# Output projection of the quantised cross attention: from a stage of its own into the attention's last steps and the mixture's first

## The chip, the cores and the metric

The kernel runs on one core of a Trainium2 chip. A core has five engines with an instruction queue each: TensorE (PE in the profile; PEld is its weight load), VectorE (DVE), ScalarE (ACT), GpSimd (POOL) and SyncE (SP, which here only starts transfers). They meet at semaphores alone. The metric is the device time of one execution in microseconds; the kernel before takes 922.24 us, the median of three runs (921.21 to 922.51).

## The reference

Two decoder layers over x, four batches of 256 tokens of 256 features (eight tiles of 128 tokens), each part followed by a residual sum and a layer norm:

```python
x = layernorm(x + L0_attn(x))            # retention
x = layernorm(x + L0_xattn(x, ctx))      # quantised cross attention
x = layernorm(x + L0_ffn(x))             # mixture of experts, two rounds
x = layernorm(x + L1_attn(x))            # time mixing
x = layernorm(x + L1_xattn(x, ctx))
x = layernorm(x + L1_ffn(x))
```

The change lies between the second line's attention and the third line:

```python
attn = softmax(q @ k.T); attn = fq_unsigned(attn)    # 16 heads, 2048 memory tokens
out = attn @ v                                       # heads side by side: 256 features
return out @ Wp + bp                                 # the output projection
# then x = layernorm(x + that), and the mixture begins
gate = x @ Wg + bg; h = x @ Wup + bup; ...
```

## The kernel before

Each stage is a block of its own, with one list of instructions for each engine; at a block's end all engines meet at a barrier before the next one starts. Four blocks matter here.

**front** does the first layer's retention and prepares the cross attention (integer keys, values and queries). POOL has little to do in it: inverse roots (`group_rstd`, `ln_rstd`) and the residual sums.

**attend** is the cross attention. Its work unit u is one head (of 16) of one of the two token tiles of a batch, 32 units to a batch, four batches. In a unit PE makes the scores (two halves of 1024, `att_pS`), DVE takes them out of PSUM with their maximum (`take`), finds the unit's maximum and the bias of the exponent (`maximum`, `bias`), ACT takes the exponent into 8-bit integers (`exps`, `att_pr`), an SP transfer turns them in pairs (`att_pk`), POOL casts them to bf16 (`expand`, `att_pt`), and PE multiplies them with the values (`values`, 16 products into `att_pO`), seven units behind the scores (LV = 7). When the 16 heads of a tile are there, DVE divides by the sum (`finish`, which writes O). Batch 0 is written out, batches 1 to 3 are a loop on each engine; what is left behind the loop are the value products of the units 25 to 31 of the last batch, and the last `finish`.

**project_out** is the output projection, in four groups n of two tiles (one batch each). PE turns O (`turn`, four 128x128 transposes into `out_pT`), ACT copies it to SBUF, PE multiplies with wp (four products of 256 columns into `out_pY`; the profile counts two instructions for one float32 product), DVE adds it to the residual X (L1375) and takes the statistics of the norm (`Norm.stats`, L1474 and L1478), POOL makes the inverse root (`Norm.rsqrt`, L1486 and L1489), DVE norms X (`Norm.apply`, L1500). Ahead of that POOL adds the bias row bp to the whole of X (L1335).

**mixture** takes the tokens in two halves (CT = 4 tiles) and two rounds. It begins with a small transpose of bias rows (L1610, `moe_pG`), its copies, `turn_tokens(0)` (eight transposes, L1622), ACT's copy of them (`tokens_in`), `gates(0)` (L1631), `up(0, 0)` (L1640), and then goes through eight experts n: PE does `up` of the next one, `swish` (L1648) and `down` of the one before (L1663), ACT `h_in` and the tanh, DVE `hidden` (L1813, L1817) and `combine` (L1832); `gate` (L1785 to L1799) and `route` on DVE make the weights with which `combine` starts.

Of the kernel before, what the change touches and what calls it, by code (L numbers as in the profile page):

```python
# [20 lines left out]
P = 128  # L21
B, S, E = 4, 256, 256
T = B * S
# [73 lines left out]
def build(nc, d, out):  # L97
    with ExitStack() as whole:
# [11 lines left out]
            bcol=sb("bcol", [P, 32]),  # L110
        )
        moe = mixture_weights(d, g, sb, sem)
        with ExitStack() as attention:
            sb, sem = places(nc, attention)
            kv = dict(kT=sb("kT", [P, H // 2, B * MEM], BF16), qT=sb("qT", [P, H, T], BF16), V=sb("V", [P, 16, E], BF16),
                      sq=sb("sq_all", [P, NT, H]), wp=sb("wp", [P, EC, E]))
# [4 lines left out]
            sb, sem = places(nc, attention)  # L121
            kv["O"] = sb("O", [P, NT, E])
            attend(nc, g, kv, moe)
            project_out(nc, g, kv)
# [15 lines left out]
        "L1_attn_ln_gamma", "L1_attn_ln_beta", "L0_xattn_bk"]  # L140
# [8 lines left out]
def front(nc, d, g, kv, kvw, moe):  # L149
# [8 lines left out]
    with ctx:  # L158
# [182 lines left out]
        def _(pool):  # L341
# [33 lines left out]

            def ln_rstd(i):
# [714 lines left out]
def attend(nc, g, kv, moe):  # L1091
# [10 lines left out]
    with ctx:  # L1102
# [9 lines left out]
        kT, qT, V, O = kv["kT"], kv["qT"], kv["V"], kv["O"]  # L1112
# [8 lines left out]
        den = sb("den", [P, 2, H])  # L1121
        pS = pb("pS", [P, 2, HK])
        pO = pb("pO", [P, 2, 512])

# [7 lines left out]
        s_ex = sem("pairs_expanded")  # L1132
        s_pv = sem("values_summed")
        s_o = sem("tiles_stored")
        s_dve = sem("dve_chain")
        s_neg = sem("scales_negated")
        nc.clear_and_free_semaphores(g["used_semaphores"])
# [31 lines left out]
        def _(pool):  # L1169
# [14 lines left out]
            with pool.Fori(1, B) as i:  # L1184
                for u in range(U):
                    expand(i, u)

        @block.tensor
        def _(pe):
# [12 lines left out]
            def values(i, u, first=False):  # L1202
                c, h = u // H, u % H
                gu = U * i + u
                pe.wait_ge(s_ex, gu + 1)
# [17 lines left out]
            for u in range(U - LV, U):  # L1223
                values(B - 1, u)

        @block.vector
        def _(dve):
# [51 lines left out]
            bias(B - 1, U - 1)  # L1279
            finish(B - 1, 1)  # L1280
# [23 lines left out]

def project_out(nc, g, kv):

    ctx = ExitStack()
    with ctx:
        def sb(name, shape, dt=F32):
            return ctx.enter_context(nc.sbuf_tensor("out_" + name, shape, dt))  # L1310

        def pb(name, shape, dt=F32):
            return ctx.enter_context(nc.psum_tensor("out_" + name, shape, dt))

        def sem(name):
            return ctx.enter_context(nc.semaphore("out_" + name))

        X, ident, rows, wp, O = g["X"], g["ident"], g["rows"], kv["wp"], kv["O"]
        oT = sb("oT", [P, EC, T])
        pT = pb("pT", [P, 2, 512])  # L1320
        pY = pb("pY", [P, 4, 512])
        s_oTp = sem("oT_in_psum")
        s_oT = sem("oT_ready")
        s_y = sem("y_in_psum")
        s_xb = sem("residual_ready")
        s_dve = sem("dve_chain")
        norm = Norm(nc, g, sem)
        block = ctx.enter_context(nc.Block())
        NG = NT // 2
        G = [range(2 * n, 2 * n + 2) for n in range(NG)]  # L1330
        tile = lambda t: X[:, t, :]

        @block.gpsimd
        def _(pool):
            nc.gpsimd.tensor_tensor(out=X[:, :, :], in0=X[:, :, :], in1=row(rows, "L0_xattn_bp", NT),  # L1335
                                    op=ALU.add).then_inc(s_xb, 1)
            for n in range(NG):
                norm.rsqrt(pool, G[n])

        @block.tensor  # L1340
        def _(pe):
            def turn(n):
                if n >= 2:
                    pe.wait_ge(s_oT, n - 1)
                for t in range(2):
                    for c in range(EC):
                        last = nc.tensor.transpose(pT[:, n % 2, c * S + t * P:c * S + (t + 1) * P],
                                                   O[:, 2 * n + t, c * P:(c + 1) * P], ident[:, :])
                last.then_inc(s_oTp, 1)

            turn(0)
            for n in range(NG):
                if n + 1 < NG:
                    turn(n + 1)
                pe.wait_ge(s_oT, n + 1)
                for t in range(2):
                    for c in range(EC):
                        last = nc.tensor.matmul(pY[:, n, t * E:(t + 1) * E], oT[:, c, (2 * n + t) * P:(2 * n + t + 1) * P], wp[:, c, :],
                                                start=(c == 0), stop=(c == EC - 1))
                last.then_inc(s_y, 1)  # L1360

        @block.scalar
        def _(act):
            for n in range(NG):
                act.wait_ge(s_oTp, n + 1)
                nc.scalar.activation(oT[:, :, n * S:(n + 1) * S], pT[:, n % 2, :].rearrange("p (c s) -> p c s", c=EC), ACT.Copy).then_inc(s_oT, 1)

        @block.vector
        def _(dve):
            chain = Chain(dve, s_dve)  # L1370
            dve.wait_ge(s_xb, 1)
            for n in range(NG):
                dve.wait_ge(s_y, n + 1)
                y = X[:, 2 * n:2 * n + 2, :]
                chain(nc.vector.tensor_tensor(out=y, in0=pY[:, n, :].rearrange("p (t e) -> p t e", t=2), in1=y, op=ALU.add))  # L1375
                norm.stats(dve, G[n], tile)
                if n:
                    norm.apply(dve, G[n - 1], tile, tile)
            norm.apply(dve, G[NG - 1], tile, tile)
# [125 lines left out]
def mixture(nc, d, g, moe, mix, mem, ffn):  # L1505
# [10 lines left out]
    with ctx:  # L1516
# [10 lines left out]
        wup, wsw, wdn, bd, wg, bg = moe["wup"], moe["wsw"], moe["wdn"], moe["bd"], moe["wg"], moe["bg"]  # L1527
        tri = sb("tri", [P, NE, NE])
# [44 lines left out]
        s_twice = sem("x_doubled")  # L1573
        s_mwp = sem("mix_weights_in_psum")
        s_mw = sem("mix_weights_turned")
        s_dve = sem("dve_chain")
        norm = Norm(nc, g, sem)
        block = ctx.enter_context(nc.Block())
# [12 lines left out]
        def _(pool):  # L1591
# [6 lines left out]
                                    pattern=[[1, NE], [-1, NE]], channel_multiplier=0).then_inc(s_cst, 1)  # L1598

# [8 lines left out]
        def _(pe):  # L1608
# [4 lines left out]
            def turn_tokens(it):  # L1613
                ch = it % CH
                src = X
                if it >= CH:
# [8 lines left out]
            def gates(it):  # L1625
                pe.wait_ge(s_xT, it + 1)
                if it:
                    pe.wait_ge(s_wT, it)
# [21 lines left out]
            def down(it, n):  # L1650
# [5 lines left out]
                before = C7 * it + n  # L1656
                for b in range(2):
# [35 lines left out]
            turn_tokens(0)  # L1693
            gates(0)
            up(0, 0)
# [36 lines left out]
        def _(act):  # L1732
# [17 lines left out]
            tokens_in(0)  # L1750
            for it in range(NI):
# [25 lines left out]
        def _(dve):  # L1777
# [81 lines left out]
            STEPS = [[0, 0, 1, 1, 1, 1, 2, 2]] + [[1, 1, 1, 1, 1, 1, 2, 1]] * (NI - 2) + [[1] * 6 + [0, 0]]  # L1859
            rounded = 0  # L1860
# [546 lines left out]
```

## Time and profile before

| | us |
|---|---|
| median of three runs | 922.24 |
| the profiled execution | 922.26 |
| its span, first to last instruction | 920.1 |
| DVE busy in the span | 721.7 (78%) |
| PE busy in the span | 709.8 (77%) |
| ACT, POOL busy | 463.1, 324.4 |
| last O written, the end of attend (551.26 + 0.42) | 551.68 |
| first TensorE instruction of mixture | 567.72 |

All times in the rows are microseconds from the span's start, but the mean duration of one instruction, which is in ns. The clock is the share of TensorE's full speed that was granted: 0.5 is 1.2 GHz, 1.0 is 2.4 GHz.

### The profile page before, as it was taken

How to read it: one execution, taken by the hardware profiler on the slowest of the kernel's cores; microseconds unless marked ns; L12 is line 12 of the kernel's file. 1: busy time of each engine (PE TensorE's matmuls, PEld its weight loads, DVE VectorE, ACT ScalarE, POOL GpSimd, SP SyncE). 2: the span in 40 equal slices, each digit the busy share in tenths (PEclk: the TensorE clock that was granted, in tenths of full speed). 3: DMA queues.
4: the chain of work that ended last, by engine and by line, in shares of the span. 5: the costliest groups of instructions: out<-in, count | busy, mean ns of one | idle time of the engine just before them, and what ended most of it. 6: DMA issues, size and time to landing. Idle time of an engine off the chain costs nothing. (4 is left out here: it accounts for less than half of the span.)

```text
span 920.1 us, 14746 instructions
## 1 busy us (share of the span) xinstructions
PE 709.8 (77%) x4979; PEld 416.1 (45%) x4979; DVE 721.7 (78%) x1562; ACT 463.1 (50%) x538; POOL 324.4 (35%) x232
## 2 busy tenths in 40 slices
PE   5999998656777767677677757999999987949653
PEld 4677766542333333233233326565555553626312
DVE  2868779867999999899899953687685879646396
ACT  5233140546888888788888861323231321213471
POOL 4002302302777877677767773000000020210002
PEclk9999898787887897878788867899997988979786
DMA  7200003102555565555545552500000000000001
GB/s 202 72 25 1 1 1 88 27 1 43 107 105 103 104 110 103 98 102 105 104 92 103 103 93 100 187 1 0 1 0 1 0 1 1 0 1 0 1 0 46
DMA packets 153559, 51.37 MB, mean 56 GB/s; under 512 B 137662, under 2 KB 152602, under 8 KB 153498
## 3 DMA queue, kind: packets, MB, share of 16 engines
q1 hardware_dynamic: 152954, 50.11, 25.5%
q8 instruction: 29, 0.48, 0.2%
q10 hardware_dynamic: 544, 0.52, 0.2%
q14 instruction: 32, 0.26, 0.1%
HBM read 16.01 MB, written 1.05 MB: 19 GB/s over the span
## 5 line engine op out<-in xcount | busy, mean ns | idle before, releaser
L1238 DVE TENSOR_SCALAR_CACHE_REDUCE att_sc<-att_pS 128x1024 f32<-128x1024 f32 x256 | 310.1, 1216 | 5.1 <-ACT att_pr L1295 2.3
L1295 ACT ACTIVATE att_pr<-att_sc,att_nb,sq_all 128x2048 uint8<-128x2048 f32 x128 | 268.0, 2094 | 52.8 <-DVE att_nb L1250 52.8
L1176 POOL CAST att_pt<-att_pk 128x2048 bf16<-128x2048 uint8 x128 | 242.4, 1896 | 115.9 <-DMA att_pk<-att_pr 113.3
L1198 PE MATMUL att_pS<-kT,qT 128*128 128x512 bf16 x512 | 192.9, 467 | 94.3 <-DVE att_sc L1238 85.8
L1198 PEld LDWEIGHTS att_pS<-kT,qT 128*128 (+1 forms) x512 | 30.8, 101 | 183.6 <-issue 124.5
L1209 PEld LDWEIGHTS att_pO<-V,att_pt 128*128 128x128 bf16 x2048 | 75.7, 101 | 53.5 <-issue 27.5
L1486 POOL TENSOR_SCALAR rstd<-mv 128x2 f32<-128x2 f32 (+1 forms) x26 | 6.3, 243 | 259.4 <-DVE mv L1478 259.4
L1209 PE MATMUL att_pO<-V,att_pt 128*128 128x16 bf16 x2048 | 73.5, 172 | 8.7 <-POOL att_pt L1176 8.7
L1744 ACT ACTIVATE moe_h<-moe_pU,bcol 128x512 f32<-128x512 f32 x32 | 22.0, 688 | 98.9 <-PE moe_pU L1640 98.9
L1640 PE MATMUL moe_pU<-moe_xT,wup 128*128 128x512 f32 x128 | 64.2, 628 | 0.0
L1813 DVE SCALAR_TENSOR_TENSOR moe_az<-moe_pZ,bcol,moe_h 128x512 f32<-128x512 f32 x32 | 24.0, 749 | 30.7 <-ACT moe_tz L1760 30.5
L1663 PE MATMUL moe_pE<-wdn,moe_hh 128*128 128x256 f32 x192 | 45.8, 381 | 2.4 <-DVE moe_xt L1832 2.4
L1663 PEld LDWEIGHTS moe_pE<-wdn,moe_hh 128*128 128x128 f32 x192 | 35.9, 190 | 19.5 <-issue 13.6
L454 ACT ACTIVATE fr_oF<-fr_pA 128x256 f32<-128x256 f32 x16 | 6.2, 386 | 62.3 <-PE fr_pA L585 62.3
L843 DVE TENSOR_TENSOR fr_ret<-fr_pS,qT 128x768 f32<-128x768 f32 x32 | 30.6, 956 | 8.0 <-PE fr_pS L570 6.9
L1640 PEld LDWEIGHTS moe_pU<-moe_xT,wup 128*128 128x128 f32 x128 | 25.3, 203 | 22.3 <-issue 21.3
L371 POOL TENSOR_SCALAR fr_vs<-fr_vs 128x32 f32<-128x32 f32 x4 | 1.2, 311 | 92.9 <-DVE fr_vs L876 92.9
L1832 DVE SCALAR_TENSOR_TENSOR moe_xt<-moe_pE,moe_w,moe_xt 128x256 f32<-128x256 f32 x80 | 33.1, 476 | 0.5
L1648 PE MATMUL moe_pZ<-moe_h,wsw 128*128 128x512 f32 x64 | 33.2, 601 | 0.0
L1760 ACT ACTIVATE moe_tz<-moe_pZ,moe_bswh 128x512 f32<-128x512 f32 x32 | 22.0, 687 | 18.7 <-PE moe_pZ L1648 18.7
L585 PE MATMUL fr_pA<-fr_ret,fr_vext 128*32 128x128 f32 x384 | 28.8, 288 | 1.1 <-DVE fr_ret L843 1.1
L572 PE MATMUL fr_pS<-fr_qs,fr_ks 32*128 32x256 f32 x128 | 24.0, 452 | 3.8 <-DVE fr_vext L834 3.2
(302 smaller groups left out, 1210.8 us busy)
## 6 DMA issues: line engine op xcount, KB each, us to landing
wdn<-in_ctx SPq DMA_DIRECT2D x4, 512.0 KB, 4.3
att_pk<-att_pr SPq DMA_TRANSPOSE x128, 3.1
ffn_wf<-in_L_ffn_w_gating SPq DMA_DIRECT2D x2, 1024.0 KB, 6.0
mem<-in_ctx SPq DMA_DIRECT2D x4, 512.0 KB, 9.3
ffn_wf<-in_L_ffn_w_linear SPq DMA_DIRECT2D x1, 1024.0 KB, 9.5
out<-X SPq DMA_DIRECT2D x4, 256.0 KB, 2.1
X<-in_x SPq DMA_DIRECT2D x1, 768.0 KB, 8.5
wup<-in_L_ffn_Wup SPq DMA_DIRECT2D x2, 384.0 KB
```

What stands on the lines that cost most here:

```text
L572: last = nc.tensor.matmul(pS[:, 2 * (p % 2) + b, 0:S], k[:, 0:P], q, start=True, stop=True)
L585: last = nc.tensor.matmul(pF[o, min(part, 1), :], vext[:, part // 2, h, :], r, start=(part < 2), stop=(part != 1))
L843: nc.vector.tensor_tensor(out=ret[:, p % 2, :, :], in0=pS[:, 2 * (p % 2):2 * (p % 2) + 2, 0:S + P], in1=D[:, h:h + 3:2, :], op=ALU.mult).t ...
L1176: nc.gpsimd.tensor_copy(pt[:, r, :].rearrange("p (j b q) -> p j b q", b=2, q=P), pk[:, r, :, :].bitcast(U8).rearrange("p j (q b) -> p j b ...
L1198: last = nc.tensor.matmul(pS[:, half, n * 512:(n + 1) * 512], qT[:, h, bass.ds((2 * i + c) * P, P)], kT[:, h // 2, k0:k0 + 512], start=Tru ...
L1209: last = nc.tensor.matmul(pO[:, c, h * HD:(h + 1) * HD], pt[:, u % R, k * P:(k + 1) * P], V[:, k, h * HD:(h + 1) * HD], start=(k == 0), st ...
L1238: nc.vector.tensor_scalar(sc[:, r, half * HK:(half + 1) * HK], pS[:, half, :], 1.0, None, ALU.mult, ALU.max, accum_out=mx[:, r, half:half ...
L1295: nc.scalar.activation(pr[:, r, :], sc[:, r, :], ACT.Exp, bias=nb[:, r:r + 1], scale=sq[:, bass.ds(gu, 1)], accum_out=den[:, c, h:h + 1]). ...
L1640: last = nc.tensor.matmul(pU[:, k % 2, :], wup[:, c, n, :], xT[:, it % 2, c, :], start=(c == 0), stop=(c == EC - 1))
L1648: nc.tensor.matmul(pZ[:, :], wsw[:, min(n, N), :], h0[:, k % 3, :], start=True, stop=True).then_inc(s_z, 1)
L1663: last = nc.tensor.matmul(o, hh[:, k % 4, t * P:(t + 1) * P], wdn[:, n, :], start=True, stop=True)
L1832: ins = nc.vector.scalar_tensor_tensor(out=x, in0=o, scalar=w[:, it % 2, t, n:n + 1], in1=x if n else X[:, ch * CT + t, :], op0=ALU.mult, ...
```

## The change

The block project_out is gone. Its four groups of two tiles now lie in three places.

In **attend**, behind the loop, PE does `turn` and `project` of the groups 0, 1 and 2 between the last seven value products. DVE copies the turned O to SBUF (ACT did it before), adds the products to X, takes the statistics of the groups 0 and 1 and norms them. POOL's last batch is written out behind its loop: its unit 30 (BY_SCALAR) is cast by ACT instead, and in its place POOL makes the two inverse roots, ahead of the cast of unit 31. The projection's PSUM is that of the scores, once all are taken.

In **mixture**, group 3 is turned behind `turn_tokens(0)`, copied by ACT, and projected behind `up(0, 0)`; `gates(0)` comes behind it. DVE adds group 3 to X, takes the statistics of the tiles 4 to 7 at once, and norms them behind the first `hidden`; `gate(0)` comes behind that.

In **front**, POOL adds bp to X in four pieces of two tiles, each when PE has read the tile for the queries: two behind the third `group_rstd`, two at the end. O now lies in the first eight rows of the bias rows (no longer needed by then), so that its instructions name `rows`; one bias row changed its place for that. wp is kept for the whole kernel.

PE, from the end of the attention's loop to the mixture's first `swish`. `att_pO` are the value products (16 for a unit), `out_pT` and `out_pY` the turned O and its projection. Before:

```order
L1221 COMPARE_AND_BRANCH
L1209 MATMUL att_pO<-V,att_pt 128x16 x112
L1102 UNCONDITIONAL_BRANCH
L1340 UNCONDITIONAL_BRANCH
L1347 MATMUL out_pT<-ident,O 128x128 x8
L1358 MATMUL out_pY<-wp,out_oT 128x256 x4
L1347 MATMUL out_pT<-ident,O 128x128 x4
L1358 MATMUL out_pY<-wp,out_oT 128x256 x4
L1347 MATMUL out_pT<-ident,O 128x128 x4
L1358 MATMUL out_pY<-wp,out_oT 128x256 x8
```

The same place now, with `att_pT` for the turned O and `att_pS` (once the scores') for the projection:

```order
L1249 COMPARE_AND_BRANCH
L1258 MATMUL att_pT<-ident,rows 128x128 x4
L1237 MATMUL att_pO<-V,att_pt 128x16 x16
L1258 MATMUL att_pT<-ident,rows 128x128 x4
L1237 MATMUL att_pO<-V,att_pt 128x16 x16
L1268 MATMUL att_pS<-wp,att_oT 128x256 x4
L1258 MATMUL att_pT<-ident,rows 128x128 x4
L1237 MATMUL att_pO<-V,att_pt 128x16 x16
L1268 MATMUL att_pS<-wp,att_oT 128x256 x8
L1237 MATMUL att_pO<-V,att_pt 128x16 x64
```

Three turns and three projections have moved ahead of the last four value products (x64).

POOL's end of attend, now (before, its loop held all 32 casts of the last batch):

```order
L1206 COMPARE_AND_BRANCH
L1198 CAST att_pt<-att_pk 128x2048 x30
L1497 TENSOR_SCALAR rstd<-mv 128x2
L1500 TENSOR_TENSOR rstd<-rstd,neghalf 128x2
L1497 TENSOR_SCALAR rstd<-mv 128x2
L1500 TENSOR_TENSOR rstd<-rstd,neghalf 128x2
L1198 CAST att_pt<-att_pk 128x2048
```

One cast is gone to ACT, and the last one stands behind two inverse roots, which wait for DVE's statistics.

DVE at the start of mixture, before; `moe_gl` to `moe_rank` are `gate`, `moe_az` and `moe_hh` are `hidden`:

```order
L1785 TENSOR_TENSOR moe_gl<-moe_pG,bg 128x32
L1789 TENSOR_REDUCE moe_gm<-moe_gl 128x4
L1790 TENSOR_TENSOR moe_cmp_gt<-moe_gl 128x256
L1791 TENSOR_TENSOR moe_cmp_eq<-moe_gl 128x256
L1792 TENSOR_TENSOR moe_ge<-moe_gl,moe_gm 128x32
L1795 TENSOR_TENSOR moe_cmp_eq<-moe_cmp_eq,moe_tri 128x256
L1797 TENSOR_TENSOR moe_cmp_gt<-moe_cmp_gt,moe_cmp_eq 128x256
L1798 TENSOR_REDUCE moe_rank<-moe_cmp_gt 128x32
L1799 TENSOR_SCALAR moe_rank<-moe_rank 128x32
L1813 SCALAR_TENSOR_TENSOR moe_az<-moe_pZ,bcol,moe_h 128x512
L1817 SCALAR_TENSOR_TENSOR moe_hh<-moe_tz,moe_az 128x512
```

Now, up to the first instruction of the same `gate`:

```order
L1899 TENSOR_TENSOR X<-moe_pE,X 128x512
L1485 BN_STATS stats<-X 128x6 x4
L1489 BN_AGGR mv<-stats 128x2 x4
L1850 SCALAR_TENSOR_TENSOR moe_az<-moe_pZ,bcol,moe_h 128x512
L1854 SCALAR_TENSOR_TENSOR moe_hh<-moe_tz,moe_az 128x512
L1511 TENSOR_SCALAR X<-X,mv,rstd 128x256 x4
L1822 TENSOR_TENSOR moe_gl<-moe_pG,bg 128x32
```

The add and the statistics stand ahead of the first `hidden`, and the norm and the whole of `gate` have come between it and the second.

The diff, cut to what the above speaks of:

```diff
@@ front, gpsimd
+            def biased(i):
+
+                pool.wait_ge(s_xqp, i + 1)
+                nc.gpsimd.tensor_tensor(out=X[:, 2 * i:2 * i + 2, :], in0=X[:, 2 * i:2 * i + 2, :],
+                                        in1=row(rows, "L0_xattn_bp", 2), op=ALU.add)
...
                 group_rstd(i)
+                if i + 2 == B:
+                    biased(0)
+                    biased(1)
...
                     ln_rstd(i)
+                    biased(2)
+                    biased(3)
@@ attend, gpsimd
-            with pool.Fori(1, B) as i:
+            with pool.Fori(1, B - 1) as i:
                 for u in range(U):
                     expand(i, u)
+            for u in range(U):
+                if u != BY_SCALAR:
+                    expand(B - 1, u)
+                if u == BY_SCALAR:
+                    for tiles in G:
+                        norm.rsqrt(pool, tiles)
@@ attend, tensor
+            def turn(n):
+                pe.wait_ge(s_o, 2 * n + 2)
...
+            def project(n):
+
+                if n == 0:
+                    pe.wait_ge(s_mx, 2 * U * B)
+                pe.wait_ge(s_oT, n + 1)
...
+            turn(0)
+            values(B - 1, U - 7)
+            turn(1)
+            values(B - 1, U - 6)
+            project(0)
+            turn(2)
+            values(B - 1, U - 5)
+            project(1)
+            project(2)
+            values(B - 1, U - 4)
+            values(B - 1, U - 3)
+            values(B - 1, U - 2, ready=(s_exa, 1))
+            values(B - 1, U - 1, ready=(s_ex, U * B - 1))
@@ attend, vector
+            def turned(n):
+                dve.wait_ge(s_oTp, n + 1)
+                if n >= 2:
+                    dve.wait_ge(s_y, n - 1)
+                nc.vector.tensor_copy(oT[:, n % 2, :], pT[:, n % 2, :]).then_inc(s_oT, 1)
+
+            def added(n):
+                dve.wait_ge(s_y, n + 1)
...
+            turned(0)
+            turned(1)
+            added(0)
+            turned(2)
+            norm.stats(dve, G[0], tile)
+            added(1)
+            norm.stats(dve, G[1], tile)
+            added(2)
+            for tiles in G:
+                norm.apply(dve, tiles, tile, tile)
             finish(B - 1, 1)
@@ attend, scalar
+            u, r = BY_SCALAR, BY_SCALAR % R
+            act.wait_ge(s_tr[r], 16 * uses(B - 1, u) + 16)
+            act.wait_ge(s_pv, U * (B - 1) + u - R + 1)
+            nc.scalar.activation(pt[:, r, :].rearrange("p (j b q) -> p j b q", b=2, q=P),
+                                 pk[:, r, :, :].bitcast(U8).rearrange("p j (q b) -> p j b q", b=2), ACT.Copy).then_inc(s_exa, 1)
...
-def project_out(nc, g, kv):
...
@@ mixture, tensor
             turn_tokens(0)
+            for t in range(2):
+                for c in range(EC):
+                    last = nc.tensor.transpose(pE[:, 0, c * 2 * P + t * P:c * 2 * P + (t + 1) * P], O[:, LT[t], c * P:(c + 1) * P], ident[:, :])
+            last.then_inc(s_oTp, 1)
+            pe.wait_ge(s_xT, 1)
+            up(0, 0)
+            pe.wait_ge(s_oT, 1)
+            for t in range(2):
+                for c in range(EC):
+                    last = nc.tensor.matmul(pE[:, 1, t * E:(t + 1) * E], oT[:, c, t * P:(t + 1) * P], wp[:, c, :], start=(c == 0), stop=(c == EC - 1))
+            last.then_inc(s_y, 1)
             gates(0)
-            up(0, 0)
@@ mixture, vector
+                    if it == n == 0:
+                        entry.apply(dve, range(CT, NT), lambda t: X[:, t, :], lambda t: X[:, t, :], done=s_xn)
+                        gate(0)
```

## Rows read from the trace of the kernel before

**Rows 1.** Window of the projection: us; PE, PEld, DVE, ACT, POOL busy; clock; transfers.

```profile
552.00:568.00 16.00, 11.22 (x49) 9.29 (x49) 9.18 (x28) 2.39 (x4) 8.77 (x13) 0.82 0.00 0
```

**Rows 2.** The transfers that turn units 30 and 31, by source line.

```profile
L1160 SPq DMA_TRANSPOSE att_pk<-att_pr x2: 1232/1232/1232, 543.0 to 545.0; - x2
...
DMA to landing us min/median/max: 3.0/3.0/3.0
```

**Rows 3.** POOL's timeline from 540: start, duration, instruction, idle before.

```profile
542.66 5.57 POOL L1176 CAST att_pt<-att_pk 128x2048 bf16<-128x2048 uint8 x3 [1.91 <-DMA att_pk<-att_pr]
548.38 1.90 POOL L1176 CAST att_pt<-att_pk 128x2048 bf16<-128x2048 uint8 x1 [0.15 <-issue]
552.00 4.52 POOL L1335 TENSOR_TENSOR X<-X,rows 128x2048 f32<-128x2048 f32 x1 [1.72 <-SPq L1308]
...
560.96 0.28 POOL L1486 TENSOR_SCALAR rstd<-mv 128x2 f32<-128x2 f32 x1 [1.07 <-DVE mv L1478]
561.33 0.74 POOL L1489 TENSOR_TENSOR rstd<-rstd,neghalf 128x2 f32<-128x2 f32 x1
```

**Rows 4.** PE's timeline from 540.

```profile
552.01 1.94 PE L1347 MATMUL out_pT<-ident,O 128*128 128x128 f32 x8 [1.08 <-PEq L1102]
553.78 3.12 PE L1358 MATMUL out_pY<-wp,out_oT 128*128 128x256 f32 x8
...
557.18 1.89 PE L1358 MATMUL out_pY<-wp,out_oT 128*128 128x256 f32 x8
```

**Rows 5.** DVE's timeline from 540.

```profile
540.59 0.21 DVE L1250 TENSOR_SCALAR att_nb<-att_mx,att_nsq 128x1 f32<-128x1 f32 x1
...
551.26 0.42 DVE L1258 TENSOR_TENSOR O<-att_pO,att_den 128x256 f32<-128x256 f32 x1
557.01 0.69 DVE L1375 TENSOR_TENSOR X<-out_pY,X 128x512 f32<-128x512 f32 x1 [5.33 <-PE out_pY L1358]
...
558.52 0.25 DVE L1478 BATCH_NORM_AGGREGATE mv<-stats 128x2 f32<-128x6 f32 x2
...
566.67 0.74 DVE L1500 TENSOR_SCALAR X<-X,mv,rstd 128x256 f32<-128x256 f32 x2 [0.61 <-POOL rstd L1489]
```

**Rows 6.** ACT's timeline from 540.

```profile
542.70 2.08 ACT L1295 ACTIVATE att_pr<-att_sc,att_nb,sq_all 128x2048 uint8<-128x2048 f32 x1
```

**Rows 7.** Windows of 1 us; the granted clock stands behind POOL.

```profile
542.00:543.00 1.00, 0.00 (x0) 0.00 (x0) 0.00 (x0) 1.00 (x3) 0.34 (x1) 0.72 1.08 202
...
556.00:557.00 1.00, 1.00 (x7) 0.80 (x6) 0.00 (x0) 0.00 (x0) 0.52 (x1) 0.95 0.00 0
...
580.00:581.00 1.00, 1.00 (x4) 0.47 (x3) 0.00 (x0) 0.00 (x0) 0.00 (x0) 1.00 1.08 363
```

**Rows 8.** PE's timeline, the start of mixture.

```profile
567.72 0.27 PE L1610 MATMUL moe_pG<-ident,brow 22*128 22x22 f32 x1 [4.75 <-PEq L1308]
...
571.41 3.58 PE L1631 MATMUL moe_pG<-wg,moe_xT 128*128 128x8 f32 x16 [1.18 <-ACT moe_xT L1748]
574.85 6.23 PE L1640 MATMUL moe_pU<-moe_xT,wup 128*128 128x512 f32 x8
580.91 1.02 PE L1648 MATMUL moe_pZ<-moe_h,wsw 128*128 128x512 f32 x2
```

**Rows 9.** DVE's timeline, the start of mixture.

```profile
575.13 0.19 DVE L1785 TENSOR_TENSOR moe_gl<-moe_pG,bg 128x32 f32<-128x32 f32 x1 [7.72 <-PE moe_pG L1631]
...
577.73 0.18 DVE L1799 TENSOR_SCALAR moe_rank<-moe_rank 128x32 f32<-128x32 f32 x1
582.77 0.75 DVE L1813 SCALAR_TENSOR_TENSOR moe_az<-moe_pZ,bcol,moe_h 128x512 f32<-128x512 f32 x1 [4.87 <-ACT moe_tz L1760]
...
586.31 0.69 DVE L1817 SCALAR_TENSOR_TENSOR moe_hh<-moe_tz,moe_az 128x512 f32<-128x512 f32 x1
...
587.79 1.66 DVE L1832 SCALAR_TENSOR_TENSOR moe_xt<-moe_pE,moe_w,X 128x256 f32<-128x256 f32 x4
```

**Rows 10.** The end of front, DVE's timeline.

```profile
202.19 0.69 DVE L975 TENSOR_TENSOR fr_qf<-fr_pS,rows 128x512 f32<-128x512 f32 x1 [7.26 <-PE fr_pS L695]
```

More of the change, by code:

```diff
@@ L110, in build @@
             bcol=sb("bcol", [P, 32]),
+            wp=sb("wp", [P, EC, E]),
         )
+        g["O"] = g["rows"][:, 0:NT, :]
         moe = mixture_weights(d, g, sb, sem)
@@ L1136, in attend @@
         s_neg = sem("scales_negated")
+        s_oTp = sem("oT_in_psum")
+        s_oT = sem("oT_ready")
+        s_y = sem("y_in_psum")
+        norm = Norm(nc, g, sem)
+        G = [range(2 * n, 2 * n + 2) for n in range(2)]
+        tile = lambda t: X[:, t, :]
+        pY = lambda n: pS[:, n // 2, (n % 2) * 512:(n % 2 + 1) * 512]
+        BY_SCALAR = U - 2
         nc.clear_and_free_semaphores(g["used_semaphores"])
@@ L1302, in _ @@
                     exps(i, u)
-def project_out(nc, g, kv):
[L1307 to L1379, printed above, removed]
@@ L1527, in mixture @@
         wup, wsw, wdn, bd, wg, bg = moe["wup"], moe["wsw"], moe["wdn"], moe["bd"], moe["wg"], moe["bg"]
+        O, wp = g["O"], g["wp"]
+        LT = range(NT - 2, NT)
+        oT = sb("oT", [P, EC, 2 * P])
         tri = sb("tri", [P, NE, NE])
@@ L1573, in mixture @@
         s_twice = sem("x_doubled")
+        s_oTp = sem("oT_in_psum")
+        s_oT = sem("oT_ready")
+        s_y = sem("y_in_psum")
+        s_ya = sem("y_added")
+        s_xn = sem("last_tokens_normed")
         s_mwp = sem("mix_weights_in_psum")
@@ L1598, in _ @@
                                     pattern=[[1, NE], [-1, NE]], channel_multiplier=0).then_inc(s_cst, 1)
+            entry.rsqrt(pool, range(CT, NT))
             for ch in range(CH):
@@ L1656, in down @@
                 before = C7 * it + n
+                if before == 0:
+                    pe.wait_ge(s_ya, 1)
                 for b in range(2):
@@ L1693, in _ @@
             turn_tokens(0)
+            for t in range(2):
+                for c in range(EC):
+                    last = nc.tensor.transpose(pE[:, 0, c * 2 * P + t * P:c * 2 * P + (t + 1) * P], O[:, LT[t], c * P:(c + 1) * P], ident[:, :])
+            last.then_inc(s_oTp, 1)
+            pe.wait_ge(s_xT, 1)
+            up(0, 0)
+            pe.wait_ge(s_oT, 1)
+            for t in range(2):
+                for c in range(EC):
+                    last = nc.tensor.matmul(pE[:, 1, t * E:(t + 1) * E], oT[:, c, t * P:(t + 1) * P], wp[:, c, :], start=(c == 0), stop=(c == EC - 1))
+            last.then_inc(s_y, 1)
             gates(0)
-            up(0, 0)
             for it in range(NI):
@@ L1750, in _ @@
             tokens_in(0)
+            act.wait_ge(s_oTp, 1)
+            nc.scalar.activation(oT.rearrange("p c n -> p (c n)"), pE[:, 0, :], ACT.Copy).then_inc(s_oT, 1)
             for it in range(NI):
@@ L1859, in _ @@
             STEPS = [[0, 0, 1, 1, 1, 1, 2, 2]] + [[1, 1, 1, 1, 1, 1, 2, 1]] * (NI - 2) + [[1] * 6 + [0, 0]]
+            dve.wait_ge(s_y, 1)
+            x = X[:, LT[0]:LT[-1] + 1, :]
+            nc.vector.tensor_tensor(out=x, in0=pE[:, 1, :].rearrange("p (t e) -> p t e", t=2), in1=x, op=ALU.add).then_inc(s_ya, 1)
+            dve.wait_ge(s_ya, 1)
+            entry.stats(dve, range(CT, NT), lambda t: X[:, t, :])
             rounded = 0
-            gate(0)
             for it in range(NI):
```

31 lines of the change are left out of this document (20 added, 11 removed).

## The prediction

> **What bounds the kernel now.** I read the page first, then the busy time of one window, then each engine's timeline on both sides of the block project_out, and the clock in windows of 1 us. The page's chain of waits ends in the last stage and says nothing of this place, so the critical path here is put together by hand. In the projection's 16 us no engine is full: PE is busy 11.22 us, DVE 9.18, POOL 8.77, ACT 2.39 [rows 1]. They wait for each other: PE turns O from 552.01 [rows 4], DVE gets its first sum at 557.01 after 5.33 us of waiting and ends its last norm at 566.67 + 0.74 = 567.41 [rows 5]. The stretch before has the opposite trouble: DVE makes the last bias at 540.80 and is idle until it divides the last tile, written at 551.68 [rows 5]; there the end is set by the chain of the last unit alone. Its exponent starts at 542.70 and takes 2.08 [rows 6], its transfer starts at 545.0 and lands 3.0 later [rows 2], POOL casts it from 548.38 for 1.90 [rows 3], and value products and division follow. The start of mixture has slack on DVE: 7.72 us idle before `gate` and 4.87 before the first `hidden` [rows 9], while PE works at 1.2 GHz, since the clock is back at 2.4 GHz only in the window 580 to 581 [rows 7]. So the change pours work from a stretch in which everything waits into two stretches with holes.
>
> **The change, part by part.** All times are set against the profiled execution, 922.26 us (span 920.1, 2.16 around it); the median of the runs is 922.24, so nothing has to be scaled.
>
> *What goes.* From the last O at 551.68 [rows 5] to PE's first instruction of mixture at 567.72 [rows 8] are 16.04 us. In them lie two barriers: O ends at 551.68 and the next block starts at 552.00 [rows 3], the last norm ends at 567.41 and the next starts at 567.72, some 0.31 each. One stays: 15.73 us go.
>
> *The tail of attend.* Can the new work be done before the last value products? I lay it out at 2.4 GHz. DVE is free at 540.80 [rows 5]. Its copy of 512 columns out of PSUM has no row; the nearest is the sum of 512 columns, 0.69 [rows 5]; a copy reads one operand less, so from 0.3 (half of it) to 0.69, and I take 0.69. PE projects group 0 from 541.5 for 1.89 [rows 4] to 543.4; DVE adds until 544.1 and copies group 2 until 544.85. PE turns group 2 (four transposes, about 0.6, as a quarter of 1.94 at half the speed is 0.49 with a start-up), multiplies unit 27 and projects group 1 from 544.2 to 546.1. DVE adds until 546.85. The statistics of two tiles lie between the end of a sum, 557.70, and 558.77: 1.07 [rows 5], so POOL can start the second root at 547.95. The root is 0.28 and 0.74, in all from 560.96 to 562.07: 1.11 [rows 3]. POOL comes to the cast of unit 31 at 549.1, not 548.38: this is the wait that takes the removed one's place. Queued behind it on POOL is that cast alone, and for it wait PE's last value products and DVE's last division. Price: 549.1 less 548.38, **+0.75**. Below it goes to 0 when DVE's steps are shorter, since the cast can't start before its pairs land, 545.0 + 3.0 = 548.0 [rows 2]; above, the clock decides (rival 2). The other moved steps are covered: PE has projected group 2 at 548.0 and needs about 0.6 for each of the units 28 to 30, until 549.8 at most, before unit 31 at 551.1; DVE's third sum and four norms (0.69 and two times 0.74 [rows 5]) end near 550.1, while it waits for 551.7.
>
> *Unit 30 on ACT.* Its pairs land at 543.0 + 3.0 = 546.0 [rows 2]; ACT has been free since 544.9. No row shows such a cast on ACT: the nearest are 2.08 for an exponent of as many elements [rows 6] and POOL's own 1.90 [rows 3]; as the bytes are read in steps of two I bound it by 1.9 and twice 2.08, and take 2.08. It then ends at 548.4, with 4.2 at 550.5; PE asks for it at 549.3 and would still be done before unit 31. So it costs nothing, and it also gains nothing by itself: unit 31's cast at 548.38 came 0.15 behind unit 30's, which ended at 548.23 (542.66 + 5.57 [rows 3]), but its own pairs had landed only at 548.0.
>
> *The start of mixture.* Before, PE comes to the first `swish` 580.91 - 567.72 = 13.19 after its first instruction. Now, with the same zero: PE goes on when ACT has copied the tokens, at 571.41, +3.69 [rows 8]; the four added transposes lie beside that copy. Then come `up`, the projection, `gates`, `up`. At 2.4 GHz: two `up` are 3.66 (of the 6.23 in the row 5.15 lie before 580.0, at half the speed, and 1.08 behind [rows 7, 8]), the projection 1.75 (1.89 less the start-up [rows 4]), `gates` half of 3.44 (571.41 to 574.85 [rows 8]), 1.72: 7.1 in all. When does the clock rise? In project_out PE had worked almost without a break since 552.01 when it got 2.4 GHz, early in the window 556 to 557 [rows 4, 7]. I let it rise as far into the work here, where the turns begin 0.54 after the zero: at +4.65; by then 0.5 of the 7.1 is done, and `swish` starts at +4.65 + 6.65 = +11.3, 1.9 earlier than before. DVE gives that back: from `swish` to the first `combine` were 587.79 - 580.91 = 6.88 [rows 8, 9]; now between them stand 1.86 until `hidden`, 0.75 and 0.69, two times 0.74 for four norms, `gate` with 2.78 (575.13 to 577.91), another 1.44 of `hidden`, and 0.8 of `route` (587.00, the end of `hidden`, to 587.79 [rows 9]): 9.8. `combine` comes at +21.1, and before it came at 587.79 - 567.72 = +20.07. Price **+1.0**. The sum, the statistics and the root of group 3 lie beside `gates` and `up`, in DVE's hole. Bounds: +0.5 when the clock rises with the turns, +2.5 when it rises 3 us later than I take it.
>
> *POOL in front.* Four adds of 512 columns instead of one of 2048 with 4.52 [rows 3], some 1.2 each. The last waits for the last turn of X and lies in DVE's 7.26 idle before 202.19 [rows 10]; the others lie where POOL idles and DVE works. I take **0**, with POOL's idle time and DVE's waits as the cover, and 4.8 if there is none (rival 3).
>
> Sum: -15.73 + 0.75 + 1.0 + 0 = **-14.0**, so 922.26 - 14.0 = **908.3 us**.
>
> **The rivals.**
>
> 1. *The tail costs nothing.* DVE's steps are shorter or POOL's root earlier, and the pairs of unit 31 land last as before; and the clock is up sooner in mixture. For it: the margin missed is 0.7. Against: eight steps in a row have to be shorter. 908.3 - 0.75 - 0.5 = 907.1 us.
>
> 2. *PE is at 1.2 GHz in the tail.* For it: before, the clock fell in the window 542 to 543, when PE had done little but a few value products [rows 7]. Against: PE is now at work there. If it falls and stays low, a projection is 3.12 [rows 4] and a turn 0.97: group 0 is projected at 544.2, group 1 at 548.9, its root is there at 551.75, unit 31 is cast at 553.7, and O is written at 555.1, where the forecast has 552.4: 911.0 us. If it comes back after a few us, about 1.1 is lost: 909.4 us.
>
> 3. *The adds in front hold up DVE.* Before, the add stood where DVE waited anyway [rows 1, 3]. If a POOL add and a DVE instruction exclude each other, each add can cost up to its 1.2: 908.3 + 4.8 = 913.1 us. Against: of the four, one lies in DVE's idle time [rows 10], and front has waits that swallow some. The Trainium skill's page "SBUF — State Buffer", section "Who interferes with whom", states such a rule: a VectorE instruction with two SBUF operands contends with a GpSimd instruction that reads SBUF, and whichever is second waits for the whole of the first. No run here shows it yet.
>
> 4. *Slower: the cast on ACT is slow.* Reading bytes in steps of two and writing bf16 is a form that the trace doesn't have for ACT. The place is the value products of unit 30, behind which those of unit 31, the last division and the barrier wait. It decides from the point where it ends later than 550.5, and eats the whole gain when it ends at 564.5, with 18.2 us for 2048 elements: nine times the row's 2.08 [rows 6]. At 20 us the kernel takes 908.3 + 15.8 = 924.1 us. Against: POOL does the same in 1.90.
>
> **How the numbers follow.** Forecast, 907.4 to 909.4: 0.50. Rival 1: 0.17. Rival 2: 0.24. Rival 3: 0.06. Rival 4: 0.03. The range of 906.5 to 911.6 leaves out rival 4, most of 3 and the far end of 1. About 0.2% (1.8 us) is what a measurement of this kernel can tell from no change. Every case but the fourth is faster by more: 0.96 with a remainder for what I did not see; within 0.2%: 0.01; slower: 0.03.
>
> **What would show it.** In the profile after: the cast of unit 31 some 0.7 behind the landing of its pairs, with a DVE statistic as what POOL waited for; the projections in the tail at 1.9 each; the last O near 552.4 and PE's first instruction of mixture near 552.7; `swish` 11 to 12 us behind that, the first `combine` 20.5 to 22; ACT's cast near 2.1; front's end where it was. I am wrong if the tail's projections take 3.1, if front's DVE work is later by over 1 us, or if attend's loop itself moves.

## The result, and the profile after

The changed kernel takes 912.84 us (median of 4 runs, 907.46 to 914.72) against 922.34 (4 runs, 921.21 to 922.51) of the kernel before: ratio 0.9891 [0.9858, 0.9924]. The forecast was 908.3 us, with a range of 906.5 to 911.6. The direction was right; the time lies 1.2 us above the range, and the runs spread over 7 us, which nothing in the forecast allowed for. The profiled execution took 912.64 us (span 910.9). A run more than 1.5% above the fastest of its kernel is left out of comparisons; only one variant below has such runs.

**The tail of attend.** POOL's timeline in the tail, after (start, duration, instruction, and in brackets the idle time before it with what ended it):

```profile
551.83 0.22 POOL L1497 TENSOR_SCALAR rstd<-mv 128x2 f32<-128x2 f32 x1 [1.03 <-DVE mv L1489]
552.13 0.75 POOL L1500 TENSOR_TENSOR rstd<-rstd,neghalf 128x2 f32<-128x2 f32 x1
553.25 1.99 POOL L1198 CAST att_pt<-att_pk 128x2048 bf16<-128x2048 uint8 x1 [0.36 <-DMA att_pk<-att_pr]
```

The second root waits 1.03 us for a DVE statistic, as forecast, and ends at 552.88. But the cast of unit 31 does not start then. It waits for its pairs, which landed 3.0 us after their issue before [rows 2], and now need 4.2. These are the answers on the last transfer and on what the DMA queues moved while it ran:

```profile
L1182 SPq DMA_TRANSPOSE att_pk<-att_pr x1: 1232/1232/1232, 548.8 to 548.8; - x1
...
DMA to landing us min/median/max: 4.2/4.2/4.2
```

```profile
q1 hardware_dynamic: 1408, 0.34, 82.9%
q8 instruction: 1, 0.02, 2.2%
```

The second line, of the kind `instruction`, is a load of the kernel's code, one packet. Before, no such load lies between 545 and 548. DVE, ACT and PE in the tail:

```profile
544.37 0.21 DVE L1310 TENSOR_SCALAR att_nb<-att_mx,att_nsq 128x1 f32<-128x1 f32 x1
...
551.71 0.69 DVE L1350 TENSOR_TENSOR X<-att_pS,X 128x512 f32<-128x512 f32 x1
552.43 2.95 DVE L1511 TENSOR_SCALAR X<-X,mv,rstd 128x256 f32<-128x256 f32 x4
...
556.18 0.42 DVE L1318 TENSOR_TENSOR rows<-att_pO,att_den 128x256 f32<-128x256 f32 x1
```

```profile
549.80 1.91 ACT L1389 ACTIVATE att_pt<-att_pk 128x2048 bf16<-128x2048 uint8 x1 [1.14 <-DMA att_pk<-att_pr]
```

```profile
545.33 1.96 PE L1268 MATMUL att_pS<-wp,att_oT 128*128 128x256 f32 x8 [1.30 <-DVE att_oT L1345]
...
547.97 3.70 PE L1268 MATMUL att_pS<-wp,att_oT 128*128 128x256 f32 x16
551.51 1.35 PE L1237 MATMUL att_pO<-V,att_pt 128*128 128x16 bf16 x48
555.30 0.56 PE L1237 MATMUL att_pO<-V,att_pt 128*128 128x16 bf16 x16 [2.44 <-POOL att_pt L1198]
556.93 0.21 PE L1631 MATMUL moe_pG<-ident,brow 22*128 22x22 f32 x1 [1.07 <-PEq L1112]
```

From the last bias to the last write of O are 556.60 - 544.37 = 12.23 us, before 551.68 - 540.59 = 11.09 [rows 5]: +1.14, where +0.75 was forecast. From there to PE's first instruction of mixture are 0.33, before 16.04: the block is gone at its forecast price.

**The start of mixture.** PE's and DVE's timelines:

```profile
567.65 1.02 PE L1671 MATMUL moe_pZ<-moe_h,wsw 128*128 128x512 f32 x2
```

```profile
570.82 1.38 DVE L1511 TENSOR_SCALAR X<-X,mv,rstd 128x256 f32<-128x256 f32 x4
572.11 0.18 DVE L1822 TENSOR_TENSOR moe_gl<-moe_pG,bg 128x32 f32<-128x32 f32 x1
...
577.18 1.66 DVE L1869 SCALAR_TENSOR_TENSOR moe_xt<-moe_pE,moe_w,X 128x256 f32<-128x256 f32 x4
```

`swish` comes 10.72 us after PE's first instruction (forecast 11.3, before 13.19 [rows 8]), the first `combine` 20.25 (forecast 21.1, before 20.07 [rows 9]): +0.18 for +1.0.

**The front.** It ends 3.3 us later than before [rows 10]; the forecast had no change. DVE's and POOL's timelines, after:

```profile
156.70 0.96 DVE L853 TENSOR_TENSOR fr_ret<-fr_pS,qT 128x768 f32<-128x768 f32 x1 [1.27 <-PE fr_pS L580]
157.58 0.67 DVE L919 TENSOR_REDUCE fr_qmax<-fr_qf 128x32 f32<-128x512 f32 x1
158.28 0.77 DVE L920 TENSOR_SCALAR fr_qmax<-fr_qmax 128x32 f32<-128x32 f32 x1
...
192.83 0.97 DVE L920 TENSOR_SCALAR fr_qmax<-fr_qmax 128x32 f32<-128x32 f32 x1
...
205.52 0.69 DVE L985 TENSOR_TENSOR fr_qf<-fr_pS,rows 128x512 f32<-128x512 f32 x1 [7.27 <-PE fr_pS L705]
```

```profile
156.52 2.50 POOL L378 TENSOR_TENSOR X<-X,rows 128x512 f32<-128x512 f32 x2
...
192.49 1.27 POOL L378 TENSOR_TENSOR X<-X,rows 128x512 f32<-128x512 f32 x1
```

The row at 158.28 ends at 159.05, POOL's second add at 159.02; the row at 192.83 ends at 193.80, POOL's third add at 193.76. The same instruction takes 0.18 where no add runs, in the trace of before:

```profile
155.74 0.18 DVE L910 TENSOR_SCALAR fr_qmax<-fr_qmax 128x32 f32<-128x32 f32 x1
...
190.30 0.18 DVE L910 TENSOR_SCALAR fr_qmax<-fr_qmax 128x32 f32<-128x32 f32 x1
```

DVE was held until POOL had finished. The fourth add lies in DVE's idle time, as forecast.

**A boundary in mixture.** The distance between the two traces stays near -10.6 us from the start of mixture until 649. There PE's clock falls, which before it does one iteration later. Mixture has four iterations (two halves of the tokens, two rounds) and so three boundaries between them; the fall is at the second after and at the third before. After, PE at the second boundary:

```profile
646.57 0.69 PE L1690 MATMUL moe_pE<-bd,moe_wT 8*128 8x256 f32 x2 [1.14 <-DVE moe_hh L1854]
...
649.41 1.05 PE L1692 MATMUL moe_pE<-wdn,moe_hh 128*128 128x256 f32 x2
...
656.56 3.42 PE L1663 MATMUL moe_pU<-moe_xT,wup 128*128 128x512 f32 x4
```

And the granted clock there in windows of 1 us (window, length, PE busy, clock, transfers):

```profile
648.00:649.00 1.00, 1.00 (x5) 1.00 0.00 0
649.00:650.00 1.00, 1.00 (x4) 0.71 0.00 0
655.00:656.00 1.00, 1.00 (x3) 0.50 0.00 0
660.00:661.00 1.00, 1.00 (x3) 1.00 0.00 0
```

0.50 is 1.2 GHz, 1.00 is 2.4. Ahead of the fall PE ran `gates` (products of 8 columns), `swish` and `up`, waited 1.14 us, and ran products with 8 rows among others. The fall costs 4.9 us: the distance between the traces goes from -10.62 to -5.74. The one of before, 702.9 to 713.1, costs the same and takes the distance back to -10.62. In these two executions they cancel.

### The profile page after: what moved, and what is told of

Its sections match the earlier page's. It is cut to its first block and busy times, and to the rows that moved or that the text cites. A ratio compares the mean times of both kernels' runs of the same rounds, so it can differ in the third digit from the quotient of the medians.

```text
span 910.9 us, 14656 instructions
## 1 busy us (share of the span) xinstructions
PE 701.0 (77%) x4937; PEld 415.0 (46%) x4979; DVE 726.8 (80%) x1565; ACT 463.1 (51%) x536; POOL 321.7 (35%) x232
## 5 line engine op out<-in xcount | busy, mean ns | idle before, releaser
L1226 PE MATMUL att_pS<-kT,qT 128*128 128x512 bf16 x470 | 182.6, 471 | 101.9 <-DVE att_sc L1298 91.1
L1497 POOL TENSOR_SCALAR rstd<-mv 128x2 f32<-128x2 f32 (+2 forms) x25 | 6.0, 238 | 265.8 <-DVE mv L1489 265.7
L1663 PE MATMUL moe_pU<-moe_xT,wup 128*128 128x512 f32 x128 | 61.9, 607 | 0.3 <-ACT moe_xT L1783 0.3
```

The source lines that it names most:

```text
L1226: last = nc.tensor.matmul(pS[:, half, n * 512:(n + 1) * 512], qT[:, h, bass.ds((2 * i + c) * P, P)], kT[:, h // 2, k0:k0 + 512], start=Tru ...
L1663: last = nc.tensor.matmul(pU[:, k % 2, :], wup[:, c, n, :], xT[:, it % 2, c, :], start=(c == 0), stop=(c == EC - 1))
```

## The experiments

What was open after the first look: what the front's 3.3 us are, why the last cast waits for its pairs, and whether the runs' spread comes from the boundaries in mixture.

**The changed kernel again**, unaltered.

> The changed kernel unaltered, for a second profile and more times. Theory (the adds in front cost 2.6 us, and the clock falls at a boundary between two iterations of mixture at a place that differs from execution to execution): the end of front is again about 3 us later than in the profile of before, of which 2.6 lie at the adds; the cast of a norm's TENSOR_SCALAR beside the third add takes again about 0.97 us; the time lies between 907 and 915 us, and the stretch at half clock near 649 to 660 us may lie elsewhere. Rival (the front's delay is chance of one execution): the end of front lies within 1 us of the profile of before.

It took 911.65 us (907.79 to 916.57, 6 runs). The profiled execution is the one of 907.79, and it has no fall at a boundary:

```profile
646.50 0.69 PE L1690 MATMUL moe_pE<-bd,moe_wT 8*128 8x256 f32 x2 [1.14 <-DVE moe_hh L1854]
...
649.35 0.59 PE L1692 MATMUL moe_pE<-wdn,moe_hh 128*128 128x256 f32 x2
...
653.15 1.88 PE L1663 MATMUL moe_pU<-moe_xT,wup 128*128 128x512 f32 x4
```

The same work as in the last rows, with the same wait of 1.14 ahead of it, at the same time to 0.07 us, and four `up` products in 1.88 instead of 3.42. The two traces stand level at 583 (-0.06 us) and 4.95 apart at 661: their whole difference is this one fall. Front ends 1.15 us later than before, not 3: the other 2.2 of the first profile belong to that execution, in which 0.9 of them had come by 20 us and the stretch at half clock near 150 was 10.2 us long, and 6.8 here and in before. The adds show the same two holds as above, DVE ending with POOL's adds (158.10 beside 158.07, 191.63 beside 191.60); this time a copy was held too:

```profile
156.13 0.74 DVE L923 COPY sq_all<-fr_qmax 128x32 f32<-128x32 f32 x1
156.91 1.19 DVE L925 TENSOR_SCALAR fr_qrec<-fr_qrec 128x32 f32<-128x32 f32 x1
```

I expected 2.6 for the adds. DVE is 0.22 ahead of before just ahead of them and 1.15 behind at the end of front: 1.4, with like clocks.

**One add in attend for the four in front:**

```
-            def biased(i):                      # and its four calls in front
+            nc.gpsimd.tensor_tensor(out=X[:, :, :], ... ).then_inc(s_xb, 1)   # attend, POOL, first
...
+            dve.wait_ge(s_xb, 1)               # attend, DVE, ahead of its first sum
```

> The four adds in front are replaced by one of 2048 columns on POOL at the start of attend, where POOL has nothing to do for some 12 us. Theory (the adds hold up DVE in front): about 2.6 us less than the changed kernel, some 910 us against 912.7, and the end of front is within 0.7 us of the profile of before; the add in attend may hold up DVE there in turn, by up to its 4.5. Rival (front's delay has another cause): no change within 0.5 us, and the end of front stays some 3 us behind before.

908.62 us (907.56 to 909.66, 4 runs); front ends 1.13 us later than before and 2.19 earlier than in the changed kernel. Part of the theory holds; but of the 2.19, 1.03 had come by 19.5 us, before any add. The stretch at half clock near 150 is 10.2 us long in both traces, so the other 1.16 are what the adds cost there. This profile has no fall at a boundary, and the first one of the changed kernel has, so the price of the adds is not to be read from the times.

**The adds in front alone, in the kernel before:**

> The kernel before with one part of the change alone: the four adds of 512 columns in front in place of the one of 2048 in the output projection. Theory (adds in front cost 2.6): slower than before by 2.6 us, 924.9, front ends near 204.8 instead of 202.2, and nothing is gained in the projection, where the add lay beside a wait. Rival (no cost, as predicted): 922.3 us and front's end within 0.7 us of before.

922.86 us (12 runs) against 922.07 (23 runs): 1.0006 [0.9996, 1.0016]. The 2.6 us are refuted, since the interval ends at 1.5; 1.2 and 1.4 lie within it, and so does 0. Front's end is 2.8 us behind, with the long half-clock stretch near 150 again.

**The cast ahead of the second root:**

```
-                    for tiles in G:
-                        norm.rsqrt(pool, tiles)
+                    norm.rsqrt(pool, G[0])
+            norm.rsqrt(pool, G[1])          # behind the last cast; DVE's second norms behind finish()
```

> The changed kernel with POOL's cast of unit 31 ahead of the second inverse root, and the norms of the second group behind the last division. Theory (the root makes the cast late, the predicted +0.75 that measured +1.14): the cast starts within 0.4 us of the landing of its pairs, the last value products end 0.7 to 1.1 us earlier, and the two norms behind the division take back some 0.7 of it before the barrier, so the time gains 0 to 0.5. Rival (something else sets the cast): it starts as late behind the last bias as in the changed kernel, 7.6 us.

A miss. The cast waits 2.67 us for its pairs with nothing ahead of it and starts 9.1 us behind the last bias, where the changed kernel has 8.9; the transfer lands 4.4 behind its issue. So with a landing that late it is not the root that holds the cast. And the times spread: seven runs lie between 907.87 and 920.01 us, the other five between 922.80 and 927.31. The profiled execution is one of those five, 927.16; its clock falls at all three boundaries, from 609, 656 and 704.

**A filler at each boundary.** One matmul of 512 columns whose product nobody reads, into a PSUM tile that is free there:

```
                 up(it + 1, 0)
+                nc.tensor.matmul(pX[:, 0, :], wup[:, 0, 0, :], xT[:, (it + 1) % 2, 0, :], start=True, stop=True)
                 down(it, N)
```

> The changed kernel with one matmul more at each of the three boundaries between iterations of mixture, 512 columns whose product nobody reads, where PE waits 0.58 us for DVE between up and down. Theory (the spread of 907 to 917 comes from the TensorE clock: in some executions it falls at such a boundary, where PE has done products of 8 columns and 8 rows, and each fall costs 4 to 5 us): the stretches at half clock near the boundaries go or become rarer, and the times lie closer together, at 907 to 909. Rival (the spread has another cause, or the clock falls whatever PE does there): the spread of 907 to 917 stays, and each execution is up to 1 us longer.

906.77 us (903.11 to 908.24, 5 runs), 0.9827 [0.9809, 0.9845] of before: the lowest median of all versions, below both kernels. But its profiled execution, 908.24, is no faster than the one of the unaltered change that has no fall, 907.79. The three runs of 903 to 907 have a mean granted clock of 0.88, the other two 0.867; they left no trace, so part of the low median can lie elsewhere than at the boundaries. In the profile there is no fall at a boundary; the clock in windows over the three:

```profile
596.00:612.00 16.00, 16.00 (x63) 1.00 0.01 2
640.00:656.00 16.00, 15.71 (x62) 1.00 0.01 2
680.00:700.00 20.00, 20.00 (x76) 1.00 0.00 0
```

> The same with three such matmuls at each boundary, some 1.4 us of work where 0.58 are free. Theory (clock): if one is too little, three keep the clock up at all three boundaries; the times lie together at 907 to 911, the 0.9 us that do not fit being paid up to three times. Rival (other cause): 907 to 917 as before, plus up to 2.7.

911.87 us (910.6 to 913.33, 5 runs). The spread goes as well, and the matmuls that do not fit into the wait are paid for: this trace loses 4.85 us on that with one between 580 and 694.

> The variant with the cast ahead of the second root, which ran from 907.9 to 927.3 with four stretches at half clock in mixture in its profile (from 609, 656, 704 and 748), with one matmul more at each boundary. Theory (clock): the falls from 609, 656 and 704 go, and the times come down to 907 to 911. Rival (other cause): 908 to 927 again.

909.69 us (907.65 to 909.98, 4 runs): a spread of 12 us, 20 with the five high runs, becomes 2. That is the clearest verdict on the clock: nothing else differs, and the two profiles part by 4.9 us at each of the three boundaries. The windows over the boundaries of the variant without the filler had been:

```profile
606.00:622.00 16.00, 15.42 (x34) 0.68 0.00 1
652.00:670.00 18.00, 16.86 (x37) 0.72 0.01 1
700.00:717.00 17.00, 16.26 (x36) 0.70 0.00 1
```

> The kernel before with one such matmul at each boundary. Its profile has one fall of the clock at the second boundary, 702.9 to 713.1, worth some 4.8 us. Theory (clock): about 917.5 where the fall goes, against 922.1. Rival: 922 to 923, no change beyond the matmul's own time.

921.12 us (917.65 to 924.93, 12 runs), 0.9991 [0.9976, 1.0007]: not the 917.5 expected. In its profile the boundaries are free of falls, and the 4.85 us of the fall of before are won; it lies at the third boundary, not at the second as I had written (5.07 us behind the trace of before ahead of it, 0.22 behind it). But this execution, of 923.36 us, had lost 3.7 by the end of front, where nothing is changed against before, and 1.4 more until the third boundary. So front too differs between executions, by as much as in the first profile of the changed kernel, and in the time of before the filler's gain is not shown. With the filler in both, the medians differ by 921.12 - 906.77 = 14.35 us, give or take some 2 us by the two intervals.

Of the six profiles without a filler (three boundaries each), 5 of 18 boundaries have a fall, three of them in the one execution of 927.16; of the seven with one, none of 21.

**The code load moved.** In the thirteen traces the last transfer falls into two groups: it lands 3.7 to 4.6 us behind its issue where a load on queue q8 starts 0.9 to 1.3 us behind the issue (eight traces), and 3.0 or 3.1 where none does (five). The attention's other transfers say the same. Of all 1664 in the thirteen traces, 1017 have no load of code between 1.6 us before their issue and 3.0 behind it, and they land 3.0 to 3.2 behind the issue; 27 have one on q8, and no other, that starts 0.8 to 1.6 behind it, and land after 3.6 to 5.0; where such a load starts 2.4 or more behind (71), they land after 3.0 to 3.2. The kernel before has a late one too, for unit 28 (issue 538.1, landing 4.3 behind), where nothing is changed. In two of the five PE's order was changed so that PE should come to that point in its code later (both with the filler):

```
             turn(2)
-            values(B - 1, U - 5)
             project(1)
             project(2)
+            values(B - 1, U - 5)
```

> The changed kernel with the one matmul at each boundary of mixture (fill1_after, 906.8 us), and in the tail of attend PE projects groups 1 and 2 ahead of the value products of unit 27. Theory (the last transfer of pairs lands 4.2 to 4.4 us after its issue, not 3.0, because a load of 16 KB of code, queue q8, comes 1 us behind the issue, and it comes when PE gets to a certain instruction): PE gets there about 1.7 us later, the load starts at about 2.8 us behind the issue instead of 1.0, the transfer lands 3.0 to 3.4 behind its issue, and the cast of unit 31 starts some 0.9 us earlier (then behind the second root): about 906. Rival (the transfer is late because of what DVE or ACT do beside it): it lands 4.2 to 4.4 behind its issue again, and the time is that of fill1_after.

The transfer lands 3.0 behind its issue at 547.4, and the load starts at 549.9. On the last transfer, and POOL's timeline:

```profile
L1182 SPq DMA_TRANSPOSE att_pk<-att_pr x1: 1232/1232/1232, 547.4 to 547.4; - x1
...
DMA to landing us min/median/max: 3.0/3.0/3.0
```

```profile
549.96 0.22 POOL L1497 TENSOR_SCALAR rstd<-mv 128x2 f32<-128x2 f32 x1 [0.22 <-DVE mv L1489]
550.27 0.71 POOL L1500 TENSOR_TENSOR rstd<-rstd,neghalf 128x2 f32<-128x2 f32 x1
550.94 2.03 POOL L1198 CAST att_pt<-att_pk 128x2048 bf16<-128x2048 uint8 x1
```

Now the cast has no wait in front of it but the root: it starts as the root ends, 0.5 us after the landing. From the last bias to the last write of O are 11.46 us, +0.37 on before, where the changed kernel has +1.14 and +1.50 in its two profiles. The time, 908.03 us (907.13 to 910.18, 5 runs), does not show the gain against 906.77, which was measured beside other runs; whether it is kept to the end is open.

> The same with POOL's cast of unit 31 ahead of the second root and the second group's norms behind the last division. Theory (code load): the cast starts within 0.4 us of the landing at 3.0 to 3.4 behind the issue, the last tile of O is written 1.2 us earlier than in the changed kernel, and the two norms behind it take 0.7 back: about 906.2. Rival: the landing is 4.4 behind its issue, and the time is 0.4 longer than with the filler alone.

The transfer lands 3.0 behind its issue here too. On the last transfer, and POOL's and PE's timelines:

```profile
L1182 SPq DMA_TRANSPOSE att_pk<-att_pr x1: 1232/1232/1232, 550.1 to 550.1; - x1
...
DMA to landing us min/median/max: 3.0/3.0/3.0
```

```profile
553.42 2.00 POOL L1198 CAST att_pt<-att_pk 128x2048 bf16<-128x2048 uint8 x1 [1.31 <-PE att_pO L1237]
```

```profile
552.33 1.75 PE L1237 MATMUL att_pO<-V,att_pt 128*128 128x16 bf16 x64
```

The cast starts 0.3 us after the landing at 553.1, as the theory had it. The profile puts its wait down to PE: the cast needs the buffer that unit 27's products read, and these now stand behind two projections. But they are the first quarter of the PE row and end by about 552.8, ahead of the landing, so it is the landing that the cast waits for. From the last bias to the last write of O are 11.11 us, +0.02 on before: with the load and the root out of the way the last O is as early as before. The norms behind the division take 0.6 back (0.95 from the last O to PE's first instruction of mixture, instead of 0.33). The time does not show this gain: 908.81 us (905.87 to 910.08, 5 runs).

> The filler at each boundary of mixture, and one add of 2048 columns on POOL at the start of attend in place of the four adds in front. Theory (among executions with the same clock in front the adds cost 1.2 us): 905.6 against 906.8 of the filler alone, front ends 1.2 us earlier, and the add in attend costs nothing. Rival (nothing gained): 906.8, because attend's DVE gives it back beside the larger add.

907.97 us (901.67 to 909.33, 6 runs) against 906.77: no gain to be seen. The last transfer takes 4.6 us here, with a load at 547.2, 1.2 behind its issue. So for the adds in front only the traces speak, 1.2 us against the run without them and 1.4 in the second profile; the times neither show nor exclude it.

## Why the prediction was wrong, step by step

Two steps failed. The sum was made against one execution and had no term for the clock behind the first `combine`; there a fall at a boundary of mixture, 4.9 us, parts, as far as the profiles show, the executions above the range from those within it. And the adds of POOL in front were put at 0, with waits as the cover; they hold DVE, and some 1.2 us of that stay. The moved work itself came close to its price: -15.71 + 1.14 + 0.18 = -14.39 in the first profile, for -14.0.

- *What goes, 15.73.* Right: 16.04 - 0.33 = 15.71.
- *The tail, +0.75.* The mechanism is there: the second root ends 552.88 - 544.37 = 8.51 us behind the last bias, and forecast were 549.1 - 540.59 = 8.51. What I took for granted was the landing at 3.0 behind the issue. It came at 4.2, a little after the root, and made it +1.14. With the load elsewhere the root alone sets the start of the cast (the run with the projections first, +0.37), and with the root behind the cast as well the last O comes at +0.02. That the load causes the late landing is shown by moving it with PE's order, and by the other transfers of the attention, late with a load 0.8 to 1.6 us behind their issue and at 3.0 to 3.2 with no load at all; which engine's code it is was not tested.
- *The start of mixture, +1.0.* Too high, +0.18: the clock rose 3.1 to 4.1 us after PE's first instruction (the second row below), a little sooner than assumed (4.65), and from `swish` to `combine` were 9.53 us, not 9.8. In the second profile it is +0.45.
- *POOL in front, 0.* Wrong, and the step that fails by its mechanism: rival 3 is real. The adds that lie beside DVE's work hold an instruction of DVE until they end; some 1.2 us of the 4.8 remain at the end of front (1.16 against the run without the adds, 1.4 in the second profile). The held instructions are a copy and TENSOR_SCALARs with one SBUF operand, and a reduction and a product with PSUM beside the same adds ran at full speed (0.67 and 0.96 us). The sentence of the Trainium skill quoted under rival 3 is on instructions with two SBUF operands. The Trainium skill's page "SBUF — State Buffer", section "Who interferes with whom", names copies and tensor_scalar among those that can take both ports, and the rows agree with it.
- *Rivals.* 1 and 4 did not come (ACT's cast took 1.91 us). 2 did not: PE was at 2.4 GHz through the whole tail:

```profile
544.00:557.00 13.00, 8.19 (x111) 7.25 (x109) 10.01 (x25) 6.28 (x7) 8.24 (x11) 1.00 0.50 72
...
560.00:561.00 1.00, 0.68 (x3) 0.33 (x2) 0.00 (x0) 0.99 (x2) 0.00 (x0) 0.67 1.04 430
```

- *What no step had: the clock in mixture.* The sum was made against one execution, in which the clock falls once in mixture, and took everything behind the first `combine` as unchanged. It isn't: executions of the changed kernel have a fall at a boundary or none, at 4.9 us, and the ten times of the unaltered change stand in two groups, 907.5 to 909.0 (4 runs) and 912.6 to 916.6 (6 runs). The only profile of the low group has no fall, and the filler removes the high group. That each run of the high group has one is inferred.
- *The sum.* In the first profile: -15.71 + 1.14 + 0.18, and 3.75 at the first scores of attend (about 1 of it the adds, the rest differs between executions), make -10.6 in mixture; the two falls cancel; 1.4 more is lost in the stages behind mixture, where stretches at half clock are longer (not studied). That is -9.2 of the span. The low group's agreement with 908.3 is partly luck: no fall (-4.9) against front, tail and later stages. With the filler in both kernels the change is worth 14.35 us, give or take 2; forecast were 14.0. That supports the size of the sum, not each of its terms.

## What to carry to other kernels

Before a change is priced against one profile, look at the TensorE clock in the whole of it, also far behind the change: a stage in which the clock falls in one execution and not in the next can give or take more than the change's smaller terms, and a single useless matmul in a wait can be worth more than an edit. Work moved onto POOL beside DVE is not free where DVE copies or scales at that moment. A transfer on the critical path can be late because code is loaded beside it, so a latency read from one trace need not hold for another order of instructions.

## What the runs showed of the hardware that I had not expected

- The same four norms take 2.95 us beside POOL's cast of 1.99 and 1.38 without it; POOL's cast of unit 31 took 1.90 before, and 1.99 and 2.12 in the two profiles of the changed kernel.
- A load of 16 KB of code (0.9 to 1.7 us) that started about 1 us behind the issue of the last transposing transfer, of 1408 packets, moved its landing from 3.0 to between 3.7 and 4.6 us; one that started 2.5 behind did not.
- With the same instructions at the same time to 0.07 us, the clock fell in one execution and not in the other.
